# A graph, mixer and expert layer: the mixer-column copy, the routing choice and the experts' scatters reordered

### What does this kernel compute?

```python
xn = layernorm(x)                                   # 3125 nodes x 256
x = x + gnn(xn, edges) + mix(xn)                    # gnn: 53125 edges, mix: linear attention and a small MLP
y = layernorm(x)
# ffn: top-1 routing over 8 experts of capacity C = ceil(1.25 * 3125 / 8) = 489
probs = softmax(y @ gate_w + gate_b); idx = argmax(probs); prb = probs[idx]
pos = running count of earlier tokens of the same expert
kept = pos < C
buf[idx, pos] = y                                   # kept tokens only
ybuf = relu(buf @ w1 + b1) @ w2 + b2                # 256 -> 1024 -> 256, per expert
y_tok = nan_to_num(ybuf[idx, pos] * prb * kept)     # limits +-10000
return x + y_tok
```

### Which lines change?

1. ScalarE: `cols_take` of slot 2 stands before `gives` instead of after it.
2. Routing of groups 4 and later in the loop: `choose` is cut into `choose` (five linked operations, end of slot 3) and `count` (the other eight, end of slot 4); all stood in slot 2, ahead of `picks`, `hots` and `gates`. `places` and `settle` move from slot 3 to slot 6 (slot 5 in the last group), `highest` from slot 4 (slot 6 in the last group) to the end of slot 7.
3. Experts: the four scatters of one expert no longer wait for one another; the wait is once per expert. Rows of empty slots get an index out of bounds and are dropped; before, they were added to spare rows.
4. The last answer of the last expert is made in two halves of 128 columns, on TensorE and VectorE; its scatter is still one.

```diff
+    def count(self, d, n):      # what stood behind is_lt in choose
+        own = Own(d, self.own, self.links(n) + 6)
         own.link(d.scalar_tensor_tensor(out=shown, in0=shown, scalar=float(EXPERTS), in1=number, op0=ALU.mult, op1=ALU.add))
...
+        def settled(r):
+            return 6 if r + 1 < NR else 5
...
-                if k == 3 and r >= 4:
+                if k == settled(r) and r >= 4:
                     route.places(t, r - 4)
...
-                if at == (2, True):
+                if at == (2, "gives"):
                     pairs.cols_take(a, r)
...
+                side_work(r, k, "gives")
                 if real(i + 1):
                     gives(i + 1, k + 1)
                 side_work(r, k, True)
...
-                if at == (2, False) and r >= 4:
+                if at == (3, True) and r >= 4:
                     route.choose(d, r - 4)
+                if at == (4, True) and r >= 4:
+                    route.count(d, r - 4)
+                if at == (7, True) and r >= 3:
+                    d.wait_ge(pairs.logit_done, r - 2 if first else r - 1)
+                    route.highest(d, r - 3)
...
-                    if r + 1 < NR:
-                        d.wait_ge(pairs.logit_done, r - 2)
-                        route.highest(d, r - 3)
-                if k == 3 and r >= 4:
+                if k == settled(r) and r >= 4:
                     route.settle(d, r - 4)
...
+    def pieces(e, c):
+        return ((0, D),) if (e, c) != (EXPERTS - 1, CT - 1) else ((0, D // 2), (D // 2, D))
...
-                                         ans[0:n, h, c, :], None, compute_op=ALU.add).then_inc(x.added, 16)
-                    g.wait_ge(x.added, 16 * (CT * e + c + 1))
+                                         ans[0:n, h, c, :], None, bounds_check=REAL_TILES * P - 1, oob_is_err=False,
+                                         compute_op=ALU.add).then_inc(x.added, 16)
+                g.wait_ge(x.added, 16 * CT * (e + 1))
...
-                own.link(d.tensor_scalar(empty[:, h, :], number_, 0.0, route.spare[:, 0:1], ALU.is_equal, ALU.mult))
+                own.link(d.tensor_scalar(empty[:, h, :], number_, 0.0, float(FAR), ALU.is_equal, ALU.mult))
...
+                    for k, (lo, hi) in enumerate(pieces(e, c)):
+                        one, high = ans[0:n, h, c, lo:hi], over[0:n, lo:hi]
```

More of the change, by code:

```diff
@@ L929, in __init__ @@
         self.pos, self.off = b("pos", [P, self.WIDEST]), b("off", [P, self.WIDEST])
-        self.put, self.spare, self.warm = b("put", [P, TILES], i32), b("spare", [P, 1]), b("warm", [P, 1])
+        self.put, self.warm = b("put", [P, TILES], i32), b("warm", [P, 1])
         self.own, self.shifted, self.exped, self.hot_ready, self.place_done, self.put_ready, self.moved = (sem("r_" + name) for name in self.SIGNALS)
@@ L938, in constants @@
         g.iota(self.v["send_all"][:, :, D + 1:DS], [[P, TILES], [0, 1]], base=1, channel_multiplier=1,
-               allow_small_or_imprecise_dtypes=True).then_inc(done, 1)
-        g.iota(self.spare[:, :], [[1, 1]], base=REAL_TILES * P + 1, channel_multiplier=1,
                allow_small_or_imprecise_dtypes=True).then_inc(done, 1)
@@ L967, in choose @@
         w, own = hi - lo, Own(d, self.own, self.links(n) + 1)
-        shown, probs, hot = self.shown[:, 0:w, :], self.probs[:, 0:w, :], self.hot[:, 0:w, :]
-        best, sums, pick, number = self.best[:, 0:w], self.sums[:, 0:w], self.pick[:, 0:w], self.number[:, 0:w, :]
+        shown, probs = self.shown[:, 0:w, :], self.probs[:, 0:w, :]
+        best, sums = self.best[:, 0:w], self.sums[:, 0:w]
         d.wait_ge(self.exped, n + 1)
@@ L976, in choose @@
         own.link(d.tensor_tensor(shown, probs, self.widen(self.best, w), ALU.is_lt))
+    def count(self, d, n):
+        lo, hi = self.BATCHES[n]
+        w, own = hi - lo, Own(d, self.own, self.links(n) + 6)
+        shown, hot, best = self.shown[:, 0:w, :], self.hot[:, 0:w, :], self.best[:, 0:w]
+        pick, number = self.pick[:, 0:w], self.number[:, 0:w, :]
         own.link(d.scalar_tensor_tensor(out=shown, in0=shown, scalar=float(EXPERTS), in1=number, op0=ALU.mult, op1=ALU.add))
@@ L1495, in slot @@
                     pairs.logit(d, r - 2)
-                    d.wait_ge(pairs.logit_done, r - 1)
-                    route.highest(d, r - 3)
                 if real(i - 1):
@@ L1513, in _ @@
                 route.choose(d, NR - 4)
+                route.count(d, NR - 4)
                 for c in range(2):
@@ L1543, in _ @@
                 route.choose(d, NR - 3)
+                route.count(d, NR - 3)
                 route.settle(d, NR - 3, banks[2])
@@ L1952, in _ @@
                     route.choose(d, n)
+                    route.count(d, n)
                     route.settle(d, n)
@@ L2055, in _ @@
                     n = LIVE[c]
[L2056 to L2066, removed]
-                        own.rest(idle)
-                        own.link(d.copy_predicated(one, over[0:n, :], row[0:n, :]))
+                    for k, (lo, hi) in enumerate(pieces(e, c)):
+                        d.wait_ge(x.y_done, CT * e + c + 1 + k)
+                        one, high = ans[0:n, h, c, lo:hi], over[0:n, lo:hi]
+                        d.tensor_tensor(one, banks[4 + (c + k) % 2][0:n, lo:hi], x.b2[0:n, h, lo:hi], ALU.add).then_inc(x.ans_ready, 1)
+                        d.wait_ge(x.ans_ready, CT * e + c + 1 + k)
+                        own.link(d.tensor_scalar(one, one, rows[0:n, h, c, D:D + 1], None, ALU.mult))
+                        own.link(d.tensor_tensor(high, one, one, ALU.not_equal))
+                        own.rest(idle)
+                        own.link(d.copy_predicated(one, high, zero_row[0:n, lo:hi]))
+                        for row, limit, op in ((top_row, BIG, ALU.is_gt), (low_row, -BIG, ALU.is_lt)):
+                            own.link(d.tensor_scalar(high, one, limit, None, op))
+                            own.rest(idle)
+                            own.link(d.copy_predicated(one, high, row[0:n, lo:hi]))
                     d.sem_inc(x.guarded, 1)
@@ L2107, in _ @@
                     n = LIVE[c]
[L2108 to L2114, removed]
+                    for k, (lo, hi) in enumerate(pieces(e, c)):
+                        ready(t, x.ans_ready, CT * e + c + k - 1)
+                        for f in range(FC):
+                            if c == 0:
+                                t.wait_ge(x.m_ready, FC * e + f + 1)
+                            last = nc.tensor.matmul(banks[4 + (c + k) % 2][0:n, lo:hi], mid[:, f, c * P:c * P + n], x.w2[h][:, f, lo:hi],
+                                                    start=(f == 0), stop=(f == FC - 1))
+                        last.then_inc(x.y_done, 1)
                     if c == 1 and e + 1 < EXPERTS:
```

### What did one profiled run look like?

How to read it: one execution, slowest core, us unless ns; L and a number is a source line. 1 busy time by engine, 2 the same in 40 slices (tenths; PEclk the granted TensorE clock), 3 DMA queues, 4 the chain that set the end, 5 groups by cost and what they waited for, 6 DMA issues and landing times.

```text
span 1288.9 us, 19286 instructions
## 1 busy us (share of the span) xinstructions
PE 1132.1 (88%) x5726; PEld 702.1 (54%) x5726; DVE 883.0 (69%) x2544; ACT 604.8 (47%) x1480; POOL 628.3 (49%) x593
## 2 busy tenths in 40 slices
PE   5999969999989797979798888989888659999994
PEld 4777735555546364646454555545545437766663
DVE  4877657878787868686868787878777614555443
ACT  2454336656565555565646465646465321212220
POOL 2443476666665657575747475746465102222221
PEclk9999979999999898999989899989899869999998
DMA  9664367777776667585757576757575413345521
GB/s 271 221 231 156 126 189 222 198 205 219 223 220 196 197 193 207 165 225 162 222 160 214 174 211 179 214 167 212 175 201 179 158 38 102 102 106 125 152 40 16
DMA packets 134537, 224.63 MB, mean 174 GB/s; under 512 B 31134, under 2 KB 87140, under 8 KB 134424
## 3 DMA queue, kind: packets, MB, share of 16 engines
q0 software_dynamic: 38960, 114.71, 32.5%
q1 hardware_dynamic: 95464, 108.61, 27.7%
HBM read 191.25 MB, written 33.69 MB: 175 GB/s over the span
## 4 chain that ended last, share of the span: by engine, by line
PE 56%; DVE 14%; ACT 6%; issue 4%; DMA 4%; DVEq 1%; POOL 1%; SPq 0%; POOLq 0%; ACTq 0%
PE bank L1181 9%; PE bank L2103 8%; PE bank L2112 8%; PE bank L731 7%; PE bank L1197 6%; DVE arena L1430 5%; PE bank L740 4%; PE bank L1180 4%; DVE arena L1436 3%; PE bank L1205 3%; PE bank L710 2%; DMA arena<-kv_table,f_idx 2%; ACT f_give L1323 2%; PE bank L1189 1%; DMA f_row<-in_dst_row 1%
## 5 line engine op out<-in xcount | busy, mean ns | idle before, releaser
L1143 POOL DMA_INDIRECT arena<-kv_table,f_idx x416 | 472.1, 1135 | 318.6 <-PE bank L1197 152.2
L1331 ACT ACTIVATE f_dkv<-bank 128x512 f32<-128x512 f32 x416 | 225.0, 593 | 138.7 <-PE bank L1181 138.3
L1430 DVE TENSOR_TENSOR arena<-arena,f_dkv 128x2048 f32<-128x2048 f32 x104 | 237.2, 2281 | 19.2 <-DMA arena<-kv_table,f_idx 16.6
L1181 PE MATMUL bank<-w_side,f_attr 64*128 64x512 f32 x832 | 222.2, 610 | 0.0
L1197 PE MATMUL bank<-arena,f_give 128*64 128x256 f32 x832 | 125.1, 424 | 34.0 <-DVE f_agg_turned L1424 28.9
L1436 DVE CUSTOM_DVE_ANT_0 arena<-bank,arena 128x256 f32<-128x256 f32 x416 | 151.7, 421 | 3.6
L2035 POOL DMA_INDIRECT out_rows<-x_ans,x_target x32 | 51.5, 1609 | 191.0 <-DVEq L2069 98.5
L1323 ACT ACTIVATE f_give<-f_give,f_gate 128x64 f32<-128x64 f32 x416 | 110.0, 344 | 20.6 <-DVE f_gate L1416 20.6
L2112 PE MATMUL bank<-arena,x_mid 128*128 128x256 f32 (+1 forms) x512 | 113.0, 379 | 0.0
L2103 PE MATMUL bank<-x_cols,arena 128*128 128x489 f32 x256 | 107.9, 580 | 0.7 <-ACT x_cols L2076 0.7
L2112 PEld LDWEIGHTS bank<-arena,x_mid 128*128 128x128 f32 (+1 forms) x512 | 94.5, 186 | 18.1 <-issue 3.5
(11 more groups left out here) (232 smaller groups left out, 1722.7 us busy)
## 6 DMA issues: line engine op xcount, KB each, us to landing
f_row<-in_dst_row SPq DMA_DIRECT2D x52, 504.0 KB
arena<-in_e_w SPq DMA_DIRECT2D x16, 1024.0 KB, 7.0
f_attr<-in_attr_pair SPq DMA_DIRECT2D x52, 256.0 KB
arena<-kv_table,f_idx POOLq DMA_INDIRECT x416, 4.4
f_window<-parts_table SPq DMA_DIRECT2D x104, 63.0 KB
kv_table<-n_kv SPq DMA_DIRECT2D x25, 256.0 KB, 2.0
parts_table<-n_parts SPq DMA_DIRECT2D x25, 192.0 KB, 1.9
slots<-n_zeros SPq DMA_DIRECT2D x16, 258.0 KB, 4.1
```

The lines of the kernel that those rows point to most:

```text
L1143: g.indirect_dma_start(kv[:, (place % RING) * QUAD + j, :], None, kv_table, bass.IndirectOffsetOnAxis(ap=idx[:, (place // 2) % RING, (plac ...
L1181: nc.tensor.matmul(out_, attr[part, (n // 2) % 2, at:at + P], w[part, :], start=False, stop=True).then_inc(proj_done, 1)
L1331: a.activation(dkv[:, (n % 2) * QUAD + j, :], banks[PROJ_BANKS[j]][:, :], ACT.Silu).then_inc(silu_done, 1)
L1430: d.tensor_tensor(here, here, dkv[:, (n % 2) * QUAD:(n % 2 + 1) * QUAD, :], ALU.mult).then_inc(mul_done, 1)
```

### How fast was the old version?

| | before |
|---|---|
| time, median of 3 (us) | 1292.87 (1292.28 to 1293.1) |
| the profiled execution: its own time, its span (us) | 1290.83, 1288.9 |
| busy: PE, DVE, ACT, POOL (us) | 1132.1, 883.0, 604.8, 628.3 |
| busy share of the span: PE, DVE, ACT, POOL | 88%, 69%, 47%, 49% |
| chain that ended last, by engine | PE 56%, DVE 14%, ACT 6%, issue 4%, DMA 4% |
| PE busy in the main stage's last 110 us (850 to 960) | 99.58 |
| PE busy from 1140 to 1240 us (experts) | 100.00 of 100 |
| mean granted TensorE clock | 0.947 of full speed |

### What did the forecast say?

TensorE was taken to bound the main stage and the experts. 31 us from the copy's wait, minus 9 given back, plus 2 in the tail made 24 us gained: 1269 us, range 1257 to 1280.

### Faster or slower?

The kernel now needs 2.6% less time.

| | before | after |
|---|---|---|
| time, median of 4 (us) | 1292.57 (1290.74 to 1293.1) | 1259.04 (1256.24 to 1262.29) |
| ratio, with its 95% interval | | 0.9744 (0.9715 to 0.9773) |
| span of the profiled execution (us) | 1288.9 | 1255.4 |
| mean granted clock | 0.947 | 0.964 |

A forecast was written before the change was run, and what follows sets the result against it.

The forecast's parts named there:

- the wait for the mixer-column copy: Main stage, slot 2: TensorE's wait falls from 4.56 to 1.4 us a group, 31 us gained in ten groups.
- VectorE's later settling: Main stage: moved settling, about 1.2 us with its wait, nearer the node sums; 1 us a group, 9 us given back.
- the tail: Last scatter freed of waiting for the one before: 3.5 us free, about 1.5 lost to the halves, 2 us gained.
- the direction: Whole kernel: faster by over 0.2%, chance 0.94; within 0.2% 0.03; slower 0.03.
- the main mechanism: Main stage: the copy, placed ahead of the scaled one-hots on ScalarE, runs as the Silus end; 3.1 us less a group.
- the range: Whole kernel: a time from 1257 to 1280 us around the predicted 1269 us.
- The row that carried the sum: Timeline of one group's slot 2: TensorE ready at 773.44, going on at 778.00, a wait of 4.56 us.

The follow-up runs named there:

- the experts' part alone: The kernel before with only the experts' changes: scatters waiting once per expert, empty slots dropped, last answer in halves; 1291.23 us, one run.

### Why was the prediction right, and what it left out?

The forecast was 1269 us, by a sum of three terms: 31 us from the wait for the mixer-column copy, 9 us given back by VectorE's later settling, 2 us in the tail. The time was 1259.04 us; the direction, the main mechanism and the range held, and the gain was 33.5 us instead of 24. The three terms measured 29.5, 13.1 and 1.3 us, which makes 17.7: the sum by itself would have fallen short. What it left out, 11.3 us of TensorE's clock and 4.4 us of smaller waits, more than made up for that, so the agreement is in part luck.

"Nine groups" below are those between the fourth copy of the mixer columns and the thirteenth: 594.68 us before, 560.83 after, which is as much as the whole gain.

- **The wait for the copy.** It was forecast to fall from 4.56 to 1.4 us a group, since the copy would start as the Silus end instead of behind one-hots that wait for VectorE's gates. It fell to 1.30 us, from 42.5 to 13.0 us in ten groups. This is the main cause: in the nine groups it went from 38.9 to 11.7 us, 27.2 us of the 33.85. With the copy moved alone, and nothing else, the wait fell as far (11.1 us in nine groups) and the kernel gained 18.8 us.
- **The clock, left out.** TensorE's granted clock in the 3 us behind the old wait, in the group read, was 0.50 of full, 1.2 of 2.4 GHz, and the transposes and node sums there took 1.11 and 1.98 us instead of 0.66 and 1.08. After the change it stays full there in six of nine groups, and the same 2896 matmuls of the nine groups are busy for 511.70 us instead of 523.01: 11.3 us. A second trace of each main stage gave 510.15 and 526.17, 16.0 us. The row that carried the sum showed four transposes at 1.11 us; the same kernel makes four of them in 0.66 us a little earlier. The sum took the wait alone as the price of waiting. The Trainium skill's page "TensorE: Matmul & The Clock Gate", section "HAM oscillation — how this bites in real kernels", describes a matmul loop whose wait, there for a DMA, recurs in every pass and throttles the engine anew each time; this case's trace agrees in that, with the clock at 0.50 behind the wait in the group read and below full there in each of the nine groups.
- **What was given back.** The forecast was 1 us a group, 9 us, at the node sums, TensorE's matmuls that VectorE's addition releases. Measured: 9.1 us in the nine groups (21.1 to 30.2) and 13.1 in the whole stage. The 1 us was taken and not worked out, so the nearness of 9.1 is luck. With the routing moved alone the wait rose as well, to 28.0 us, and came 39 times instead of 17, as in the full change; so the moved routing makes these many small waits. The forecast put the settling at about 1.2 us with its wait. Its six operations alone take that (from 786.38 to 787.55 in the kernel before), and ahead of them VectorE waits for TensorE, 2.74 us in the old place and 1.93 in the new one. Right behind the new place TensorE waits for VectorE 2.2 us in nine groups; the larger part, 7.0 us, comes one slot later, and its cause stays open.
- **The tail.** 2 us were forecast, 1.3 came. The forecast had the last scatter freed of its wait for the one before, and that was so; but 3.5 us were counted as free, and with the last answer whole the scatter started 2.55 us sooner (20.00 instead of 22.55 us after the last expert's second product), since 1.0 us lies between the end of VectorE's last operation and the scatter even without that wait (1246.10 to 1247.10 in the changed kernel). The two halves of the last answer were priced at 1.5 us and cost 2.25, in a trace of one run. The other 1.0 us came behind the start of the last scatter.

In the nine groups 27.2 + 11.3 - 9.1 = 29.4 us; the remaining 4.4 of 33.85 are smaller idle times of TensorE, 1.0 of them its waits for scores, the rest not followed up.

Each reordering gains by itself. With the copy moved alone the kernel took 1275.03 us (18.8 gained): TensorE then waited a second time, 1.11 us in the group read, for an addition that still stood behind the choice. With the routing moved alone it took 1281.61 us (12.3 gained): the copy still stood behind the one-hots, and the wait was 2.24 us a group. In the traces the idle times overlap (17.4 and 15.2 us fewer alone, 22.5 together), and the clock seems to need both (PE busy for 2.0 and 0.2 us less alone, 11.3 together). The second is not shown: two traces of the same main stage differ by 3.2 us in this figure, and the executions without a trace gave the routing alone a mean granted clock up to 0.963, against 0.942 to 0.950 before and 0.962 to 0.966 with everything changed. The times tell no more: 18.8 + 12.3 us and 1.3 for the tail are 32.4, and the 33.5 of the whole differs from that by less than the intervals are wide.

### What carries over to other kernels?

When the busiest engine waits in each pass of a loop, look at what runs behind the wait too: if its matmuls are longer there than elsewhere, the wait's price includes them, and they become shorter only where the clock no longer falls. Find the instruction that ends the wait and ask what stands before it in its engine's order; here, moving one copy ahead of work that isn't needed until later gained 18.8 us, and moving the other engine's work out of the slot 12.3. Before halving the last piece of a pipeline, ask whether the engine that takes the halves is already behind: here it was, and the halves cost 2.25 us.

### What did the runs show of the hardware?

- The clock fell without a long wait. With the copy moved alone, in the group read, TensorE waited 1.30 us and, 1.11 us of matmuls later, again 1.11 us; the granted clock was 0.57 over the 8 us from the start of the copy, as in six of the nine groups; in the kernel before, with one wait of up to 4.6 us a group that ends in these 8 us, it was 0.58 to 0.79. With the routing moved alone it fell in nine of nine groups behind one wait of 2.24 us. In the full change a wait of 1.30 us alone left it at 1.00 in the group read; in three of the nine groups it fell there too.
- The end of the span came 8.3 us after the start of the last scatter in the changed kernel (1255.4 - 1247.10), in the experts' part alone (1289.5 - 1281.18) and with the last answer whole (1252.5 - 1244.21), and 9.3 us after it in the kernel before (1288.9 - 1279.58). Those three drop the rows of empty slots and do not chain the scatters; which of the two makes the 1.0 us was not tried.
